# Inverse roots of two layer norms on GpSimd, the last scaling on ScalarE, and an earlier load of the output bias

## The diff under test

The bias `bo` is loaded into a part of the old projection weights when the sixth residual tile is up, scaled by 0.15 on VectorE in iteration 10, and `BO` is kept there. Both norms' inverse root is `(var + eps) ** -0.5` on GpSimd, with `-mean * rstd` beside it; the root on ScalarE and the reciprocal on VectorE are gone. The second norm is applied by ScalarE as an `Identity` with scale and bias; in each stage it does so for the tile left from the stage before and the first three of its own, in the last stage for all that are left. The first norm of tiles 14 and 15 is applied behind the fourth Gelu.

```diff
-        BO = OSB[:, 0:2048].bitcast(F32)
+        BO = WP[:, 16384:18432].bitcast(F32)
...
+            def rstd(i, eps, var_done, done):
+
+                o = 8 * (i % 2)
+                eng.wait_ge(var_done, i + 1)
+                eng.tensor_scalar(st[:, o + 2:o + 3], st[:, o + 1:o + 2], eps, None, ALU.add)
+                eng.drain()
+                eng.tensor_tensor(st[:, o + 3:o + 4], st[:, o + 2:o + 3], CF[:, C_EXP:C_EXP + 1], ALU.pow)
+                eng.drain()
+                eng.tensor_scalar(st[:, o + 4:o + 5], st[:, o:o + 1], -1.0, st[:, o + 3:o + 4],
+                                  ALU.mult, ALU.mult).then_inc(done, 1)
...
@@ gpsimd, attention loop, behind masks(i + 1, 2)
+                if i >= 2:
+                    rstd(i - 2, EPS_LN, s["var1"], s["rstd1"])
                 if i + 3 < NO:
                     even_odd(i + 3)
...
@@ gpsimd, feed-forward part
+            rstd(NO - 2, EPS_LN, s["var1"], s["rstd1"])
+            rstd(NO - 1, EPS_LN, s["var1"], s["rstd1"])
             eng.wait_ge(s["bo"], 1)
+
+            eng.wait_ge(s["t_ps"], T_AT["qfT", 2 * NO - 1] + 1)
             for i in range(NO):
                 eng.wait_ge(s["x1"], i + 1)
                 if i >= 2:
-                    eng.wait_ge(s["var2"], i - 1)
+                    rstd(i - 2, EPS_LN / 4, s["var2"], s["rstd2"])
                 eng.tensor_tensor(XB[:, 1024 * (i % 2):1024 * (i % 2 + 1)], vx[i][:, 0:1024], BO,
                                   ALU.add).then_inc(s["xb"], 1)
+            rstd(NO - 2, EPS_LN / 4, s["var2"], s["rstd2"])
+            rstd(NO - 1, EPS_LN / 4, s["var2"], s["rstd2"])
...
@@ sync
+                if i == 6:
+
+                    eng.wait_ge(s["t_ps"], T_AT["rt", 5] + 1)
+                    eng.dma_start(BO, d["bo"].broadcast_to([128, D])).then_inc(s["m0"], 16)
                 if i >= 3:
                     eng.wait_ge(s["x1"], i - 2)
                 eng.dma_start(xr[i % 3], d["xres"][128 * i:128 * (i + 1), :]).then_inc(s["xr%d" % (i % 3)], 16)
-
-            eng.wait_ge(s["t_ps"], T_AT["oT", NO - 1] + 1)
-            eng.dma_start(BO, d["bo"].broadcast_to([128, D])).then_inc(s["m0"], 16)
...
@@ scalar
-            def std1(i):
-                eng.wait_ge(s["var1"], i + 1)
-                o = 8 * (i % 2)
-                eng.activation(st[:, o + 2:o + 3], st[:, o + 1:o + 2], AF.Sqrt, bias=CF[:, C_EPS:C_EPS + 1],
-                               scale=1.0).then_inc(s["std1"], 1)
...
-                if i >= 2:
-                    std1(i - 2)
...
             norm1(NO - 3)
-            std1(NO - 2)
-            norm1(NO - 2)
-            std1(NO - 1)
-            norm1(NO - 1)
...
-            eng.wait_ge(s["m0"], 16)
-            eng.activation(BO, BO, AF.Copy, bias=0.0, scale=0.15).then_inc(s["bo"], 1)
...
+                    if sc == 0 and ft == 3:
+                        norm1(NO - 2)
+                        norm1(NO - 1)
...
-                for tc in range(4):
-                    n = 4 * sc + tc
+
+                for n in range(4 * sc - 1 if sc > 0 else 0, 4 * sc + 3 if sc < 3 else NO):
                     o = 8 * (n % 2)
-                    eng.wait_ge(s["var2"], n + 1)
-                    eng.activation(st[:, o + 2:o + 3], st[:, o + 1:o + 2], AF.Sqrt, bias=CF[:, C_EPS4:C_EPS4 + 1],
-                                   scale=1.0).then_inc(s["std2"], 1)
+                    if n >= 2:
+                        eng.wait_ge(s["st%d" % (n % 2)], 16 * (n // 2))
+                    eng.wait_ge(s["rstd2"], n + 1)
+                    eng.activation(YO[:, 1024 * (n % 2):1024 * (n % 2 + 1)], xr[n % 3], AF.Identity,
+                                   bias=st[:, o + 4:o + 5], scale=st[:, o + 3:o + 4]).then_inc(s["y"], 1)
...
@@ vector
-            def rstd1(i):
-                o = 8 * (i % 2)
-                eng.wait_ge(s["std1"], i + 1)
-                eng.reciprocal(st[:, o + 3:o + 4], st[:, o + 2:o + 3])
-                eng.drain()
-                eng.scalar_tensor_tensor(st[:, o + 4:o + 5], st[:, o:o + 1], -1.0, st[:, o + 3:o + 4],
-                                         ALU.mult, ALU.mult).then_inc(s["rstd1"], 1)
...
             for i in range(NO):
-                if i >= 3:
-                    rstd1(i - 3)
                 if i >= 2:
                     residual(i - 2)
...
+                if i == 10:
+                    eng.wait_ge(s["m0"], 16)
+                    eng.tensor_scalar(BO, BO, 0.15, None, ALU.mult).then_inc(s["bo"], 1)
...
-            rstd1(NO - 3)
             for i in (NO - 2, NO - 1):
                 residual(i)
                 eng.drain()
                 var1(i)
-                rstd1(i)
-
             for i in range(NO):
...
+                if i >= 3:
+                    eng.wait_ge(s["y"], i - 2)
...
+                if i >= 2:
+                    eng.wait_ge(s["y"], i - 1)
                 eng.bn_aggr(st[:, o:o + 2], st[:, 16:28]).then_inc(s["var2"], 1)
-                eng.wait_ge(s["std2"], i + 1)
-                eng.reciprocal(st[:, o + 3:o + 4], st[:, o + 2:o + 3])
-                eng.drain()
-                if i >= 2:
-                    eng.wait_ge(s["st%d" % (i % 2)], 16 * (i // 2))
-                eng.tensor_scalar(YO[:, 1024 * (i % 2):1024 * (i % 2 + 1)], y, st[:, o:o + 1], st[:, o + 3:o + 4],
-                                  ALU.subtract, ALU.mult).then_inc(s["y"], 1)
```

More of the change, by code:

```diff
@@ L29 @@
 HEAD = [POS.index(p) for p in range(H)]
-C_SC, C_ME, C_MO, C_M, C_OMM, C_EPS, C_EPS4 = 0, 1, 2, 3, 4, 5, 6
+C_SC, C_ME, C_MO, C_M, C_OMM, C_EPS, C_EPS4, C_EXP = 0, 1, 2, 3, 4, 5, 6, 7
 C_M8, C_GB, C_XL, C_WP2, C_BP1, C_BP2, C_B1, C_B2 = 8, 268, 300, 308, 316, 317, 325, 341
@@ L77 @@
 SEMS = ("iota setup cst wo wo2_0 wo2_1 qf_last one wkc wqc qk_ps v_ps st_ps sq var std cr v kf pre pre8 stot "
-        "sfree qf8 eo eoz xlb t_ps t s_ps s p_ps p qf mask var1 std1 rstd1 x1 wp rt1 rt2 rt3 rt4 rt5 idx bias "
-        "w2 g_ps g bo xb var2 std2 y st0 st1 m0 wk0 wk1 wk2 wk3 wq0 wq1 wq2 wq3 wv0 wv1 wv2 wv3 "
+        "sfree qf8 eo eoz xlb t_ps t s_ps s p_ps p qf mask var1 rstd1 x1 wp rt1 rt2 rt3 rt4 rt5 idx bias "
+        "w2 g_ps g bo xb var2 rstd2 y st0 st1 m0 wk0 wk1 wk2 wk3 wq0 wq1 wq2 wq3 wv0 wv1 wv2 wv3 "
         "x0 x1b x2 x3 x4 x5 xr0 xr1 xr2 w1").split()
@@ L815, in _ @@
             eng.memset(CF[:, C_EPS4:C_EPS4 + 1], EPS_LN / 4)
+            eng.memset(CF[:, C_EXP:C_EXP + 1], -0.5)
             eng.memset(VX[:].rearrange("p (h c) -> p h c", c=VW)[:, :, 64:65], 1.0).then_inc(s["one"], 1)
```

## The computation

```python
def _layernorm(x, axis=-1, eps=1e-5):
    m = jnp.mean(x, axis=axis, keepdims=True)
    v = jnp.var(x, axis=axis, keepdims=True)
    return (x - m) / jnp.sqrt(v + eps)
...
# attention: x is (4, 4096, 1024), 16 heads of 16 features and 64 values
q, k, v = x @ Wq.T, x @ Wk.T, x @ Wv.T          # split into heads
qf, kf = _feature_map(q), _feature_map(k)       # layer norm, outer product: 256 features
o, z = causal linear attention of qf, kf, v     # in chunks, with a running state
attn = (o / (z + 1e-10)) @ Wo.T
x = _layernorm(x + attn)
...
# feed-forward: sel is one of 8 experts, chosen by the last row of x
h = gelu(x @ W1[sel] + b1[sel])                 # 1024 -> 2048, exact gelu
reasoned = h @ W2[sel] + b2[sel]
out = x + 0.3 * (reasoned @ Wo + bo)
return _layernorm(out)
```

## Baseline

| what | value |
|---|---|
| device time, three runs | 736.0 us median (734.21 to 772.55) |
| the profiled execution | 738.84 us, span of its slowest core 737.0 us |
| spans of the cores | 718.7 to 737.0 us |
| mean granted TensorE clock of the slowest core | 0.934 |
| busy share of the span | PE 87%, DVE 47%, ACT 41%, POOL (GpSimd) 20% |
| the chain that ended last | PE 68%, DVE 8%, DVE's queue 6%, ACT 6%, DMA 5%, issue 5% |

### One profiled run, no edit

How to read it: one execution, slowest core, us unless ns; L and a number is a source line. 1 busy time by engine, 2 the same in 40 slices (tenths; PEclk the granted TensorE clock), 3 DMA queues, 4 the chain that set the end, 5 groups by cost and what they waited for, 6 DMA issues and landing times.

```text
span 737.0 us, 12801 instructions; the slowest of 8 cores (718.7 to 737.0 us)
## 1 busy us (share of the span) xinstructions
PE 639.7 (87%) x4411; PEld 327.1 (44%) x4411; DVE 346.2 (47%) x771; ACT 299.4 (41%) x473; POOL 149.5 (20%) x203
## 2 busy tenths in 40 slices
PE   1799999999959967887798599997999799979992
PEld 0355555544546544544454245443544354434441
DVE  4388667888895854665556200072004400260016
ACT  0233336555545655656476344114421352123220
POOL 3010101221133315444444010031002200130011
PEclk9999999999956989979789889999999999999997
DMA  8933763221020014765566700011000200020002
GB/s 151 190 49 57 129 88 44 44 44 16 5 101 12 3 46 100 133 127 100 92 125 110 148 1 1 1 57 57 2 0 30 86 0 1 18 97 1 1 0 114
DMA packets 16254, 43.85 MB, mean 59 GB/s; under 512 B 2736, under 2 KB 2752, under 8 KB 15808
## 3 DMA queue, kind: packets, MB, share of 16 engines
q0 software_dynamic: 9136, 23.09, 21.0%
q1 hardware_dynamic: 7056, 19.96, 7.8%
HBM read 57.71 MB, written 8.39 MB: 90 GB/s over the span
## 4 chain that ended last, share of the span: by engine, by line
PE 68%; DVE 8%; DVEq 6%; ACT 6%; DMA 5%; issue 5%; POOL 1%; another core or an unknown queue 0%; ACTq 0%; SPq 0%; POOLq 0%
PE p L347 15%; PE p L606 15%; PE p L592 12%; PE p L337 6%; PE p L463 5%; DVEq L1096 4%; DMA osb<-bo 3%; DMA wproj<-wv 3%; PE p L362 2%; PE p L618 2%; PE p L445 2%; DVE xr L996 2%; DVE st L1097 2%; PE p L415 1%; ACT att L697 1%
## 5 line engine op out<-in xcount | busy, mean ns | idle before, releaser
L592 PE MATMUL p<-x1T,wproj 128*128 128x512 bf16 x512 | 118.6, 395 | 24.6 <-ACT wo_h L792 24.6
L1094 DVE SCALAR_TENSOR_TENSOR xr<-p,feat 128x1024 f32<-128x1024 f32 x16 | 19.4, 1215 | 229.0 <-PE p L618 229.0
L347 PE MATMUL p<-wproj 128*128 128x512 bf16 x512 | 119.6, 387 | 7.1 <-DMA wproj<-wv 7.1
L606 PE MATMUL p<-wo_h,pre 128*128 128x512 bf16 x512 | 111.1, 379 | 0.5 <-issue 0.2
L290 POOL TENSOR_TENSOR feat<-vx,osb 128x1024 f32<-128x1024 bf16 x16 | 34.1, 2135 | 290.2 <-DVE st L1100 267.7
L592 PEld LDWEIGHTS p<-x1T,wproj 128*128 128x128 bf16 x512 | 51.5, 101 | 91.1 <-issue 35.7
L347 PEld LDWEIGHTS p<-wproj 128*128 128x128 bf16 x512 | 50.3, 99 | 67.7 <-issue 12.4
L606 PEld LDWEIGHTS p<-wo_h,pre 128*128 128x128 bf16 x512 | 50.1, 98 | 60.4 <-issue 0.9
L636 ACT CAST vx<-p 128x512 bf16<-128x512 f32 x64 | 37.5, 587 | 82.1 <-PE p L347 82.1
L239 POOL TENSOR_SCALAR_AFFINE_SELECT att<-att 128x512 bf16<-128x512 bf16 x64 | 44.5, 717 | 107.9 <-ACT att L697 107.9
L792 ACT ACTIVATE wo_h<-p,cf 128x512 bf16<-128x512 f32 x64 | 42.7, 687 | 54.2 <-PE p L592 54.1
(11 more groups left out here) (173 smaller groups left out, 795.6 us busy)
## 6 DMA issues: line engine op xcount, KB each, us to landing
xr<-xres SPq DMA_DIRECT2D x16, 512.0 KB, 3.7
out<-qfT SPq DMA_DIRECT2D x16, 512.0 KB, 2.6
wproj<-xo POOLq DMA_DIRECT2D x16, 256.0 KB, 4.2
wproj<-xw POOLq DMA_DIRECT2D x16, 256.0 KB, 3.8
wproj<-wv POOLq DMA_DIRECT2D x4, 512.0 KB, 15.0
wo_h<-wo POOLq DMA_DIRECT2D x1, 2048.0 KB, 17.5
xn<-wo POOLq DMA_DIRECT2D x2, 1024.0 KB, 20.7
pre<-wk SPq DMA_DIRECT2D x4, 256.0 KB, 5.1
```

The lines of the kernel that those rows point to most:

```text
L347: ins = eng.matmul(vb[n % 3], x[:, 128 * k:128 * (k + 1)], wv3[:, k, 512 * w:512 * (w + 1)], start=(k == 0), stop=(k == 7))
L592: ins = eng.matmul(g, W1E[:, 2048 * k + 128 * ft:2048 * k + 128 * (ft + 1)], x1t3[:, k, :], start=(k == 0), stop=(k == 7))
L606: ins = eng.matmul(g, W2E[:, 1024 * f + 128 * dt:1024 * f + 128 * (dt + 1)], HSB[:, 512 * f:512 * (f + 1)], start=(f == 0), stop=(f == 15))
```

## A guess before measuring

TensorE was taken to bound the kernel, idling behind the small chains of two normalizations. Savings of 20 (borders) + 11 (feed-forward start) + 11 (attention loop) + 4 (tail) = 46 us took 736 to 690 us, range 680 to 704.

## Timing with the edit

Faster: a run takes 1.0% less time than it did.

The changed kernel took 727.56 us (median of 3 runs, 726.75 to 728.71) against 736.0 us before: ratio 0.9899, 95% interval 0.9856 to 0.9942. It is faster, by 1%, where 6% were forecast. The profiled execution has a span of 724.9 us on its slowest core, with a mean granted clock of TensorE of 0.927 of full speed (before 737.0 us and 0.934). In some executions of any kernel the cores of one half of the chip run several per cent longer at a lower granted clock; these are left out of the ratios, and where a profile has such cores, one of the other half is read.

What follows compares the result with a forecast made beforehand.

Steps and rivals of the forecast that it cites:

- the three new ones: GpSimd's three new small operations for the inverse root: 1 us per tile, which GpSimd was said to have room for.
- The stage borders: Three feed-forward borders: TensorE's 5.12 us idle and slower matmuls behind it go, 6.8 us each, 20 us in all.
- The tail: End of kernel: four tiles on VectorE lose root and scaling, the last gains a scaling on ScalarE; 4 us.
- The bias load: Feed-forward start: loaded in iteration 6, it no longer holds the first Gelu; TensorE's 9.91 us idle goes; 11 us.
- The attention loop: Residual add no longer behind the reciprocal, could start 1.1 us earlier per iteration; 11 us over thirteen iterations.
- The way to the slower side: GpSimd's power over 6 us a call, masks and additions behind it late, time near 745 us; slower given 0.01.

## Review

### Why the prediction was wrong

The main cause: the two drains in the chain of the inverse root on GpSimd. There a drain held the engine until the transfers that GpSimd had issued were done, up to 18.4 us in the changed kernel. With a semaphore in place of each drain, and the same work, the kernel took 691.55 us instead of 727.56, so the drains took back 36 of some 45 us.

The step that failed: "I put the three new ones at 1 us per tile, and GpSimd has slack." The three operations took what was said, 0.23 + 0.57 + 0.26 = 1.06 us in most tiles. The two instructions between them had no price at all. They were read as orders between small operations, but GpSimd is also the engine that issues the weight loads, and at ten of the fourteen roots in the loop its queue still had a transfer under way. The slack was GpSimd's waiting for ScalarE's squares. For work it was real for the most part: with semaphores in place of the drains TensorE waited only 6.9 us for GpSimd's copies. A wait for transfers used it up. Point by point:

- The stage borders, forecast at 6.8 us each: the changed kernel needs 71.2 us per stage in place of 78.3, 7.1 less. Right. VectorE lost the scaling and the wait for ScalarE's root, and TensorE's 5.12 us of idle time and the slow matmuls behind it went.
- The tail, forecast at 4 us: from the last stage's second product to the end 54.6 us before (682.4 to 737.0), 50.4 after (674.5 to 724.9). Right, 4.2.
- The bias load no longer holds the first Gelu, forecast at 11 us. The load did move, but the Gelu, at 423.8 us before, came at 437.5: the drain of tile 13's root stands behind the issue of two transfers of 1 MB and lasted 18.4 us, and tile 13's norm stands ahead of the Gelu. With that one drain (and the ones behind it) kept and those of the loop replaced, the kernel took 12.7 us more than with none. Without drains the stretch from the loop to the second product fell from 41.6 to 29.7 us: 11.9, about as forecast (each core against itself 9.2 to 11.6).
- The attention loop, forecast to be 11 us shorter: the residual addition did come free, TensorE's wait for it fell from 22.7 to 3.7 us. But the drain holds the copies of the query rows, and TensorE waited 33.1 us for those. The loop ended 11.9 us later than before. Without drains it ended 14.4 us earlier on the slowest core and 10.2 us on the mean of the eight, so the term was sound; its 11 us were a cut by judgement from thirteen times 1.1, and that it came so near is partly luck. With the loop's drains kept and the others replaced, the kernel took 21.9 us more than with none.
- The way to the slower side was sought in a slow power (over 6 us a call). It took 0.57 us, and with a multiplication in its place the gaps stayed, 46.1 us in 12. What was named as the danger, masks and additions late in GpSimd's order, was near the right place, since the copies stand there too, with the wrong instruction for it.
- The clock followed. From 250 us to the end of the loop the mean granted clock was 0.87 before, 0.84 in the changed kernel, 0.84 with the loop's drains alone and 0.92 without drains; in the 1 us windows from 300 and from 433 us, where TensorE had stood idle for some 6 us, it was 0.50, the lower level. So a part of the 21.9 us is probably slower matmuls behind the gaps, not the gaps: over that stretch a matmul took 105 ns on the mean with the loop's drains alone and 99 without drains. The Trainium skill, TensorE: Matmul & The Clock Gate, section "What's actually happening", says that the default state is throttled and that activity releases the throttle; these windows agree.

The sum without the drains is 20 + 11 + 11 + 4 = 46 us, 690 us; the kernel with semaphores measured 691.55. So the terms of the sum were about right for a kernel that orders its operations in another way.

The Trainium skill, GPSIMD Engine Reference, section "2.1 Instruction dispatch", asks for a wait on the producer's completion semaphore where an instruction on this engine reads partitions that another of its cores wrote in the instruction before. The runs show that such a wait is also the cheap way: 0.15 us ahead of the power, with transfers in flight or without. Whether this chain, in which each partition reads only its own values, needs any order at all was not tried.

### What to carry to other kernels

On an engine that also issues transfers, order dependent operations by a semaphore on the operation, not by a drain: here, but for its first use, a drain took no longer than a semaphore (0.15 us) while none of the engine's transfers was in flight, and up to 21 us while some were. When a chain is moved to another engine, price its waits and fences there as well as its operations, and look at what that engine has in flight at that moment. When a change brings far less than its terms, look in the new chain for gaps with no releaser, and see what stands between the two instructions in the source.

### What the hardware showed that was not expected

- A drain on GpSimd lasted until GpSimd's own transfers had ended: 9.4 us behind two weight loads, 18.4, 17.1 and 20.9 us behind two transfers of 1 MB; with a semaphore in its place 0.15 us. Whether it waits for the data or only for the last piece of the issue is not settled; the power began 0.5 to 1.0 us after the last half-microsecond with packets of that queue.
- The first drain on GpSimd took 3.2 us in the changed kernel and in the kernel before with a bare drain, and 5.5 us where it first came in the feed-forward part, with no transfer of GpSimd in flight; an order by semaphore had no such gap at its first use. In each of these gaps one packet of 0.01 or 0.02 MB of an instruction queue moved; whether that is the cause was not tried.
- A power of 128 values on GpSimd took 0.57 us, a multiplication of the same operands 0.19 us; right behind a gap some of these rows were longer, up to 1.72 and 1.33 us.
